# Projection and norm of token slice 0 inside the last pair of local attention, and feed-forward begun with that slice's tokens

**Profile.** How to read it: one execution, slowest core, us unless ns; L and a number is a source line. 1 busy time by engine, 2 the same in 40 slices (tenths; PEclk the granted TensorE clock), 3 DMA queues, 4 the chain that set the end, 5 groups by cost and what they waited for, 6 DMA issues and landing times.

```text
span 2477.2 us, 32022 instructions; the slowest of 8 cores (2457.4 to 2477.2 us)
## 1 busy us (share of the span) xinstructions
PE 2158.2 (87%) x9936; PEld 863.2 (35%) x9936; DVE 985.2 (40%) x1431; ACT 1180.3 (48%) x1461; POOL 781.6 (32%) x991
## 2 busy tenths in 40 slices
PE   4899999999988777776999999997778699999995
PEld 2422222222223432222444444442223244444443
DVE  4644444444415646656212222125665422222213
ACT  2169999999994226664231111014666333111100
POOL 2232222222204536566112511225555511321100
PEclk9899999999999889888999999999988799999996
DMA  8120000000015400020643465420002344445437
GB/s 212 26 44 9 10 1 9 10 1 1 16 54 111 157 5 13 5 39 1 98 61 54 71 101 77 95 42 9 9 5 39 55 69 65 77 75 77 82 60 246
DMA packets 59359, 135.73 MB, mean 55 GB/s; under 512 B 6464, under 2 KB 11072, under 8 KB 59200
## 3 DMA queue, kind: packets, MB, share of 16 engines
q0 software_dynamic: 45376, 84.95, 22.6%
q1 hardware_dynamic: 13824, 48.75, 6.1%
HBM read 201.83 MB, written 16.78 MB: 88 GB/s over the span
## 4 chain that ended last, share of the span: by engine, by line
PE 67%; ACT 10%; DMA 7%; issue 7%; DVE 5%; POOL 3%; DVEq 0%; SPq 0%; ACTq 0%; POOLq 0%
PE SC L1471 22%; PE CX L1543 6%; PE FL L1543 6%; PE CX L656 6%; PE SC L642 5%; ACT E L695 5%; PE FL L542 4%; PE FL L974 3%; PE SC L479 2%; PE CX L1147 2%; DMA x1s<-xt 2%; PE SC L938 2%; DMA wvo<-wv_r 2%; ACT Ei L1122 1%; PE SC L1111 1%
## 5 line engine op out<-in xcount | busy, mean ns | idle before, releaser
L1471 PE MATMUL SC<-hn,w 128*128 128x512 bf16 x2752 | 615.5, 386 | 47.5 <-ACT hn L1384 16.2
L695 ACT ACTIVATE E<-SC,negB 128x1024 bf16<-128x1024 f32 x512 | 538.8, 1118 | 24.1 <-PE SC L642 21.2
L1471 PEld LDWEIGHTS SC<-hn,w 128*128 128x128 bf16 x2752 | 272.0, 99 | 390.2 <-issue 78.2
L1485 ACT ACTIVATE gg<-SC,params 128x512 bf16<-128x512 f32 x168 | 115.2, 687 | 445.7 <-PE SC L1471 445.6
L1507 DVE SCALAR_TENSOR_TENSOR h<-SC,params,gg 128x512 bf16<-128x512 f32 (+1 forms) x176 | 131.9, 750 | 489.6 <-ACT gg L1485 480.4
L656 PE MATMUL CX<-E,va 128*128 128x512 bf16 x1024 | 304.2, 381 | 1.2 <-DVE CB L731 0.9
L642 PE MATMUL SC<-qT,kT 64*128 64x512 bf16 x1024 | 201.0, 386 | 39.0 <-ACT E L695 31.9
L1122 ACT ACTIVATE Ei<-SC,negBi 128x1024 bf16<-128x1024 f32 x144 | 154.0, 1083 | 68.1 <-PE SC L1111 67.6
L542 PE MATMUL FL<-hT,wqk 128*128 128x512 bf16 x512 | 178.9, 386 | 0.0
L578 POOL TENSOR_TENSOR sq<-qraw 128x512 bf16<-128x512 bf16 x64 | 66.5, 1038 | 350.1 <-DVE qraw L553 350.1
L1441 POOL DMA_DIRECT2D w<-w1g_t x84 | 44.8, 533 | 375.1 <-PE SC L1471 373.6
(11 more groups left out here) (142 smaller groups left out, 2578.6 us busy)
## 6 DMA issues: line engine op xcount, KB each, us to landing
w<-w_t POOLq DMA_DIRECT2D x64, 352.0 KB, 5.8
w<-w1a_t POOLq DMA_DIRECT2D x84, 256.0 KB, 4.9
w<-w1g_t POOLq DMA_DIRECT2D x84, 256.0 KB, 4.0
ctxT<-x SPq DMA_DIRECT2D x16, 512.0 KB, 18.3
xt<-x SPq DMA_DIRECT2D x16, 512.0 KB, 4.7
x1s<-xt SPq DMA_DIRECT2D x16, 512.0 KB, 5.5
xr<-x1s SPq DMA_DIRECT2D x16, 512.0 KB, 5.8
out<-xr SPq DMA_DIRECT2D x16, 512.0 KB, 6.6
```

Source lines behind the costliest of these rows:

```text
L695: e.activation(E[n % 4], SC[n % 2], AF.Exp, bias=negB[:, g % 2:g % 2 + 1], scale=0.125).then_inc(*ex.up(g, n))
L1471: m = e.matmul(ps, w1[slot][:, c * 128:(c + 1) * 128], hn[:, c, hf * 512:(hf + 1) * 512], start=c == 0, stop=c == 7)
L1485: e.activation(gg[hf], SC[1][:, hf * 512:(hf + 1) * 512], AF.Gelu, bias=b1g_sb[:, l, u:u + 1]).then_inc(*f_gl.up(l, ms, u, hf))
```

**Starting point.**

| | before |
|---|---|
| time, median of 3 (lowest to highest) | 2481.31 us (2475.65 to 2489.61) |
| the profiled execution's time | 2479.38 us |
| its span, slowest core | 2477.2 us |
| spans of the cores | 2457.4 to 2477.2 us |
| PE busy | 2158.2 us (87%) |
| ACT, DVE, POOL busy | 1180.3 us (48%), 985.2 us (40%), 781.6 us (32%) |
| chain that ended last | PE 67%, ACT 10%, DMA 7%, issue 7%, DVE 5%, POOL 3% |

**Computes.**

```python
def _layer(x, wqkv, qs, ksc, wo, lg, lb, w1, b1, w2, b2):
    ...
    o = local_attention(q, k, v)            # 8 heads of 64, window 512
    o = o.transpose(0, 2, 1, 3).reshape(b, n, INNER)
    x = x + o @ wo                          # projection, INNER = 512
    h = shift_token(x)
    mu = h.mean(-1, keepdims=True)
    var = h.var(-1, keepdims=True)
    h = (h - mu) / jnp.sqrt(var + 1e-05) * lg + lb
    h = h @ w1 + b1                         # 1024 -> 2 * 2730
    a, g = jnp.split(h, 2, axis=-1)
    h = a * jax.nn.gelu(g, approximate=False)
    x = x + h @ w2 + b2
    return x
```

**Patch.** Slice 0's projection begins one unit earlier (M = 62), the sums of its norm stand at M = 67 and 68, and centring, scaling and output of the norm begin at M = 69. Slice 1's projection moves to M = 69 to 71, in groups of 2, 3 and 3. After the pair TensorE does slice 2's projection, two half units of feed-forward on slice 0, the sums of slice 1's norm, half of slice 3's projection, a third half unit, the other half, and a fourth. Feed-forward takes the first four tiles for slice 0, then for slice 1, and the others as before. Every projection now uses the two banks FLB, where slices 2 and 3 had four. The norm of slices 0 and 1 has four buffers xc where it had two, the first 8 weight tiles have a slot each where there were 5 slots, the last pair has buffers of its own for exponentials and contexts (El, CAl, CBl, rdl) in the room of the value tiles of the other pairs, and the squares read the float32 values. The first w2 loads move from before the w1 loads to tiles 24 to 28 among them. The core of the diff:

```diff
+        last = contextlib.ExitStack()
+        El = [SB(f"El{i}", [128, 2, 512], BF16, last) for i in range(4)]
+        CAl = SB("CAl", [128, 512], F32, last); CBl = SB("CBl", [128, 512], F32, last)
+        rdl = SB("rdl", [128, 512], F32, last)
+        xc += [SB(f"xc{i}", [128, 512], F32, last) for i in (2, 3)]
+        last.close()
+        vi = SB("vi", [128, 4, NT, 3, 64], BF16, vst)
         cxi = SB("cxi", [128, 4, N], BF16, vst)
-        qi1 = SB("qi1", [128, N], BF16, vst); ki1 = SB("ki1", [128, N], BF16, vst)
-        wqi = [SB(f"wqi{i}", [128, 1024], BF16, vst) for i in range(3)]
+        more = contextlib.ExitStack()
+        w1 += [SB(f"w1_{i}", [128, 1024], BF16, more) for i in (5, 6)]
+        more.close()
+        qi1 = SB("qi1", [128, N], BF16, vst)
         wst = contextlib.ExitStack()
         qi0 = SB("qi0", [128, N], BF16, wst); ki0 = SB("ki0", [128, N], BF16, wst)
         wst.close()
         woi = SB("woi", [128, 4, 1024], BF16, vst)
+        more = contextlib.ExitStack()
+        w1 += [SB("w1_7", [128, 1024], BF16, more)]
+        more.close()
+        ki1 = SB("ki1", [128, N], BF16, vst)
...
+        def exps(M):
+            return (El if M >= 54 else Ei)[M % 4]
+        def ctx_bufs(p):
+            return (CAl, CBl, rdl) if p == 3 else (CAi, CBi, rdi)
...
-        WO_UNITS = {54 + 9 + i: [(0, 2 * i), (0, 2 * i + 1)] for i in range(4)}
-        WO_UNITS.update({54 + 14 + i: [(1, 2 * i), (1, 2 * i + 1)] for i in range(4)})
-        def wo_bank(s, c):
-            return FLB[c % 2] if s < 2 else BANK[c % 4]
+        WO_UNITS = {54 + 8 + i: [(0, 2 * i), (0, 2 * i + 1)] for i in range(4)}
+        WO_UNITS.update({54 + 15: [(1, 0), (1, 1)], 54 + 16: [(1, 2), (1, 3), (1, 4)],
+                         54 + 17: [(1, 5), (1, 6), (1, 7)]})
+        SUM_UNITS = {54 + 13: 0, 54 + 14: 1}
...
+            if s == 1 and c < 2:
+                e.wait_ge(*(ln_mu, ln_vr)[c].at(l, 0))
+            elif s or c >= 2:
+                e.wait_ge(*wi_add.at(*(l, s, c - 2) if c >= 2 else (l, s - 1, c + 6)))
             for p in range(4):
-                m = e.matmul(wo_bank(s, c), woi[:, p, c * 128:(c + 1) * 128],
+                m = e.matmul(FLB[c % 2], woi[:, p, c * 128:(c + 1) * 128],
                              cxi[:, p, s * 512:(s + 1) * 512], start=p == 0, stop=p == 3)
             m.then_inc(*wi_mm.up(l, s, c))
...
+        def act_iwo_cast(e, l, c):
+            e.wait_ge(*wi_add.at(l, 1, c))
+            e.copy(xb[:, c, 513:1025], xfT[:, c, 513:1025]).then_inc(*wi_xa.up(l, c))
...
+                    if M in SUM_UNITS:
+                        pe_ln_sums(e, l, 0, SUM_UNITS[M])
...
+                if M == 54 + 14:
+                    dve_ln_var(e, l, 0)
+                if M >= 54 + 16:
+                    dve_ln_scale(e, l, 0, M - 54 - 16)
...
-                if M >= 68:
-                    act_square(e, l, 0, 2 * (M - 68))
-                    act_square(e, l, 0, 2 * (M - 68) + 1)
-            act_irecip(e, l, 3, 3)
+                if 54 + 9 <= M < 54 + 13:
+                    act_square(e, l, 0, 2 * (M - 63))
+                    act_square(e, l, 0, 2 * (M - 63) + 1)
+                if M == 54 + 14:
+                    act_ln_rstd(e, l, 0)
+                if M == 54 + 17:
+                    act_ln_out(e, l, 0, 0)
...
-                    pool_iwo_cast(e, l, s, c)
-        ln_x2 = sem("ln_squared"); ln_sm = sem("ln_sums"); ln_mu = sem("ln_mean"); ln_ms = sem("ln_mean_sq")
+                    if s == 0:
+                        pool_iwo_cast(e, l, s, c)
+                if M >= 54 + 15:
+                    pool_ln_center(e, l, 0, M - 54 - 15)
...
+        def ln_xcb(ms, k):
+            return xc[k % (2 if ms else 4)]
...
         def pe_iwo_rest(e, l):
             for c in range(DC):
                 pe_iwo(e, l, 2, c)
-            pe_ln_sums(e, l, 0)
-            pe_ln_sums(e, l, 1)
-            for c in range(DC):
+            pe_ffn_unit(e, l, 0, 0)
+            pe_ffn_unit(e, l, 0, 1)
+            pe_ln_sums(e, l, 1, 0)
+            pe_ln_sums(e, l, 1, 1)
+            for c in range(4):
                 pe_iwo(e, l, 3, c)
+            pe_ffn_unit(e, l, 0, 2)
+            for c in range(4, 8):
+                pe_iwo(e, l, 3, c)
+            pe_ffn_unit(e, l, 0, 3)
         def dve_iwo_rest(e, l):
+            dve_ln_scale(e, l, 0, 2)
+            dve_ln_scale(e, l, 0, 3)
             dve_ictx_evict(e, l, 3, 3)
-            for c in range(DC):
+            for c in range(4):
                 dve_iwo_add(e, l, 2, c)
+                dve_ln_scale(e, l, 0, 4 + c)
             dve_ictx_scale(e, l, 3, 3)
-            dve_ln_var(e, l, 0)
+            for c in range(4, 8):
+                dve_iwo_add(e, l, 2, c)
+            dve_ffn_unit(e, l, 0, 0)
+            dve_ffn_unit(e, l, 0, 1)
             dve_ln_var(e, l, 1)
-            for c in range(DC):
+            for c in range(4):
                 dve_iwo_add(e, l, 3, c)
-                dve_ln_scale(e, l, 0, c)
-            for k in range(8, 16):
-                dve_ln_scale(e, l, 0, k)
+            for c in range(2):
+                dve_ln_scale(e, l, 0, 8 + c)
+            dve_ffn_unit(e, l, 0, 2)
+            for c in range(2, 6):
+                dve_ln_scale(e, l, 0, 8 + c)
+                dve_iwo_add(e, l, 3, 2 + c)
+            dve_ln_scale(e, l, 0, 14)
+            dve_ln_scale(e, l, 0, 15)
+            dve_ffn_unit(e, l, 0, 3)
         def act_iwo_rest(e, l):
-            for c in range(DC):
+            act_ln_out(e, l, 0, 1)
+            act_ln_out(e, l, 0, 2)
+            for c in range(4):
                 act_square(e, l, 1, c)
-            act_ln_rstd(e, l, 0)
+            act_ln_out(e, l, 0, 3)
+            act_irecip(e, l, 3, 3)
+            for c in range(4):
+                act_ln_out(e, l, 0, 4 + c)
+                act_iwo_cast(e, l, c)
+            for c in range(4, 8):
+                act_square(e, l, 1, c)
+            act_ffn_unit(e, l, 0, 0)
+            act_ffn_unit(e, l, 0, 1)
             act_ln_rstd(e, l, 1)
-            for k in range(16):
+            act_ln_out(e, l, 0, 8)
+            act_ln_out(e, l, 0, 9)
+            act_ffn_unit(e, l, 0, 2)
+            for k in range(10, 16):
                 act_ln_out(e, l, 0, k)
+            act_ffn_unit(e, l, 0, 3)
         def pool_iwo_rest(e, l):
-            for c in range(DC):
-                pool_iwo_cast(e, l, 2, c)
-            for c in range(DC):
-                pool_ln_center(e, l, 0, c)
-                pool_iwo_cast(e, l, 3, c)
+            for k in range(5, 8):
+                pool_w1(e, l, 0, k)
+            for k in range(3, 8):
+                pool_ln_center(e, l, 0, k)
+            for c in range(4, 8):
+                pool_iwo_cast(e, l, 1, c)
...
+        FFN_ORDER = ([(u, 0) for u in range(4)] + [(u, 1) for u in range(4)]
+                     + [(u, hf) for u in range(4, NU) for hf in range(2)],
+                     [(u, hf) for u in range(NU) for hf in range(2)])
+        def w1_slot(ms, k):
+            return k % 5 if ms else k if k < 8 else (k - 8) % 5
...
+            if ms == 0 and 5 <= k < 8:
+                e.wait_ge(*si_mm.at(l, 71))
+            elif ms == 0 and k >= 8 or ms and k >= 5:
+                v, h = divmod(k - (8 if ms == 0 and k < 13 else 5), 2)
...
+                e.wait_ge(*wi_mm.at(l, 3, 7))
+                e.wait_ge(*f_g.at(l, 0, 3, 1))
...
+        def pe_ffn_unit(e, l, ms, n):
+            u, hf = FFN_ORDER[ms][n]
+            for i, f in ((0, f_a), (1, f_g))[:1 if u == NU - 1 else 2]:
+                k = 2 * u + i
+                ps = SC[i][:, n % 2 * 512:(n % 2 + 1) * 512]
+                if hf == 0:
+                    e.wait_ge(*w1_sem(ms, k).at("w1", l, ms, k))
+                if n >= 2:
+                    e.wait_ge(*(f_h, f_gl)[i].at(l, ms, *FFN_ORDER[ms][n - 2]))
+                elif ms == 0:
+                    e.wait_ge(*ei.at(l, 71))
+                for c in range(DC):
+                    if u == 0 and i == 0:
+                        e.wait_ge(*hn_rdy.at(l, 2 * ms + hf, c))
+                    m = e.matmul(ps, w1[w1_slot(ms, k)][:, c * 128:(c + 1) * 128],
+                                 hn[:, c, hf * 512:(hf + 1) * 512], start=c == 0, stop=c == 7)
+                m.then_inc(*f.up(l, ms, u, hf))
...
+                for k in range(8, W1_TILES):
+                    pool_w1(e, l, ms, k)
+                    if k < 16:
+                        pool_iwo_cast(e, l, 2, k - 8)
+                    elif k < 24:
+                        pool_iwo_cast(e, l, 3, k - 16)
+                    elif k < 29:
+                        pool_w2(e, l, ms, k - 24)
+                    elif k == 29:
+                        e.wait_ge(*f_a.at(l, 0, 3, 1))
+                        e.memset(h2[:, NU - 1, :], 0.0).then_inc(*h2_z.up(l))
```

(94 more changed lines are left out.)

95 lines of the change are left out of this document (39 added, 56 removed).

**Effect.** Run time went down by 0.86%.

The change made the kernel faster by just under 1%. The ratio to the kernel before is 0.9914 (95% interval 0.9895 to 0.9933), and in a second measurement of the same kernel 0.9903 (0.9887 to 0.9920). On the 2481.31 us of before that is 2460 and 2457 us, 21 to 24 us less. (Some executions of either kernel have one die at a lower clock and take about 170 to 280 us longer; the ratios leave them out, while the median of the changed kernel's first measurement, 2679.72 us, is such a run.) The profiled execution took 2458.3 us, with a span of 2455.9 us on its slowest core.

A forecast was written before the change was run, and what follows sets the result against it. TensorE was taken to bound the kernel at 87% of its span. Of 28 us lost per layer, 11 to 13 come back as waits and 15 to 17 remain, about 31 us for both layers: 2451 us, range 2432 to 2472.

The forecast's parts named there:

- what comes back as waits: Around the projections and in the last pair: new waits take back 11 to 13 of the 28 us per layer.
- The main cause: Between last pair and feed-forward: TensorE mostly waits for the norm of slices 0 and 1; 22.7 us lost, 1150 to 1180.
- What was lost before: Between last pair and feed-forward, kernel before: about 28 us per layer, from 22.7, 3.75 idle and some 2 us.
- the wait for a weight tile: Same stretch before the change: some 2 us per layer waiting for a tile loaded in 13.88 us behind w2 loads.
- The last pair: Last pair of local attention: about 1 us more waiting per layer after the change.
- slice 2's projection: Behind the last pair: the projection takes 14 us instead of 6.9.
- The rest of the waits behind the pair: Around slice 3's projection: 3 to 5 us more waiting per layer.
- a scale at its mean of before: VectorE during the projections: often a scale of 1.06 us beside an add of 0.69 us per group of four matmuls.
- Two banks: All projections: having two banks, with VectorE's add and scale per group, adds waits; no separate size given.
- The other side: Last units through slice 3's projection: loses 18 us per layer against 15 gained, about 2487 us; slower by over 0.5%: 0.04.

The follow-up runs named there:

- the repetition: The changed kernel as it is, nothing altered, measured once more: ratio 0.9903 (0.9887 to 0.9920) to the kernel before.

**Why the prediction was right, and by how much it was off.**

The forecast was a gain of about 31 us, 2451 us, with 2432 to 2472 us as the range. The measured gain is 21 to 24 us (ratios 0.9914 and 0.9903). The direction and the mechanism were right; the gain was a quarter to a third smaller, because one term, what comes back as waits, was put too small.

**The main cause, shown.** Before the change TensorE mostly waited between local attention's last pair and feed-forward, because the norm of slices 0 and 1, 16 tiles through GpSimd, VectorE and ScalarE, ran there with little work for TensorE beside it. From 1150 to 1180 us it issued 34 matmuls, and the changed kernel issues 118. Two parts give the gain. The measure here is the stretch from local attention's first score to feed-forward's second product (411.9 us in either layer before, 399.3 to 401.6 us after). With the four early half units moved behind the norm of slice 1 it took 405.7 and 406.1 us, a loss of 4.2 to 6.4 us per layer. With slice 0's norm also taken out of the last pair it took 413.7 and 412.5 us, 8.0 and 6.4 us more. With both undone the kernel took 1.0011 times the time of before, so nothing of the gain was left in it.

How it divides between them is less firm. In both of those kernels all of feed-forward waits for slice 1's last norm output (5.3 us of idle TensorE in the first, 16.1 us in the second), which the kernel before does not do. In the second, slice 0's norm was done 35.1 us after the last context matmul and TensorE began feed-forward at 47.0 us. A kernel that starts on slice 0's tokens there, without hiding its norm in the pair, wasn't run; it could win part of the share that is put down to the hiding. For the same reason it isn't shown that the weight slots, the loads and the four buffers are worth nothing.

**What was lost before: right.** The forecast was about 28 us per layer. From the last context matmul to the second product there are 816 matmuls (64 of the projection, 64 of norm sums, 688 of feed-forward), 176.2 us at the pace of 32 in 6.91 us, and the stretch took 214.1 us. Feed-forward with everything ready loses 8.8 us of its own in such a stretch (164.3 us for 720 matmuls, 155.5 us at that pace, in the kernel with the half units moved). That leaves 29.1 us. The forecast comes so near partly by luck, since one of its terms, the wait for a weight tile, was too large (below).

**What comes back as waits: the term that was too small.** The forecast gave 11 to 13 us per layer. By the same count, with 800 matmuls in 196.9 us, 15.3 us remain behind the pair in the first layer. The last pair grew by 5.5 us, 3.5 of which are the 16 matmuls of slice 0's sums, so 2.0 us more are lost there where the forecast had about 1; the second layer and the repetition give 3.2 to 4.1. The largest miss is slice 2's projection: put at 14 us, it took 17.7 us in both layers (median over the cores), for 6.9 us of matmuls. The rest of the waits behind the pair, 4.5 us, is inside the 3 to 5 us of the forecast.

**Why that projection took so long.** The forecast priced a scale at its mean of before, 1.06 us. In the changed kernel the first scale between the adds took 4.62 to 4.64 us on all cores, because GpSimd did centrings and casts back to back until 1134.87 us, and the scale ended 0.54 us after that. Making the casts wait, and nothing else, cut the scale to 2.4 us and the projection to 15.9 us, and feed-forward's second product came 2.2 and 1.2 us sooner. TensorE's wait behind that scale fell from 4.13 to 1.06 us. Another wait, of 3.46 us for the first add, stayed as it was: two scales (1.75 us each, beside centrings) and the eviction of the last context stand ahead of that add, as read from the trace, and not tested alone.

**Two banks: not what holds the stretch.** The forecast put the added waits down to two banks for all projections and to VectorE's add and scale for each group of matmuls, and did not part the two. With four banks for slice 2, its projection took 15.0 us and its last add ended 1.4 us sooner, but feed-forward, which shares these banks and then had to wait for that add, began only 0.2 us sooner, and its second product came 1.0 and 1.9 us later. With two banks and VectorE's adds ahead of its scales the projection took 13.6 and 13.0 us, but TensorE then waited 3.9 us for the norm's output, and the second product came 1.3 and 2.1 us later. So VectorE's order sets the projection's length, and neither a shorter projection nor more banks shortened the stretch. That its limit is the norm's chain together with VectorE's share of it is the reading that fits both runs; no run took it apart further.

**The wait for a weight tile: overstated.** The forecast had 2 us in each layer. In the kernel before, this wait stood in the first layer only, on four of the eight cores, with 1.2 to 2.6 us.

**The other side.** The forecast's way to a slower kernel was slice 0's norm in the way of the last units, both banks held by VectorE's order, and a clock kept low through slice 3's projection by broken activity. The clock was granted at 0.66 in one window, 1130 to 1140 us, where TensorE issued 14 matmuls, at 1.00 in the next two, and at 0.83 in the one from 1160 us; before, it was 0.74, 0.67 and 0.50 over 30 us. So the clock was granted higher than before, not lower. The last pair did lose 2.0 to 4.1 us, and slice 2's projection took 17.7 us, but together that was less than what the change gave back.

**What to carry to other kernels.**

When a chain of small steps on three engines stands between two stages of matmuls, split it by data: one part of it can be hidden in the stage before, and the next stage can start on that part while the chain serves the other. Taken away one after the other, the early start cost 4 to 6 us per layer here and then the hiding 6 to 8. Work put beside a chain is worth less than its own length (13.8 us of matmuls gave 4 to 6 us), since it delays the chain: the norm of slice 1 was done 10.4 us later with the early half units, 6.9 us of it because its sums stood behind two of them on TensorE. Look at where the chain's own steps stand in the order of the engine that you fill.

An engine that is off the critical path and runs without a pause can hold the engine that is on it. More buffers allow such a run; no run here took the two added norm buffers back, so their part in it is not shown. Where a step of VectorE reads two operands from SBUF, look at what GpSimd does at that time, and give GpSimd's work that nobody needs yet a later place.

**What the runs showed of the hardware that was not expected.**

A scale on VectorE (128 x 512, float32, both operands in SBUF) took 0.67 to 0.69 us alone, 1.75 us where it took turns with centrings, and 4.62 to 4.64 us once in each layer. That one did not get its turn between two instructions of GpSimd: it waited through the rest of one centring (1130.15 to 1131.41 us), one more, and four casts of 0.61 us, and ended 0.54 us behind the last. With the casts made to wait it ended 0.55 us behind the last centring. An add with one operand in PSUM took 0.68 us in the middle of the same run.

Such a run does not always hold a scale. In its first part two scales got in behind the first and the second centring, with no gap on GpSimd: the first of them ended at 1127.38 us, 0.56 us behind the centring that ended at 1126.82 us, and the next centring took 1.70 us instead of 1.26. Then VectorE did two copies and an add, with the fourth centring begun before the add, and the scale after them got no turn. Why isn't shown.

The Trainium skill, page "SBUF — State Buffer", section "Who interferes with whom", says that a VectorE instruction with two SBUF inputs contends with a GpSimd instruction that reads SBUF, while one with at most one SBUF input, outside the 2-port modes, does not. The traces here agree with both, by the 4.64 and the 0.68 us. The same page of the Trainium skill, section "Summary: rules for kernel authors", says that of two such instructions the second to issue blocks until the first finishes. The two scales that took turns fit that, with a wait for one centring each (1.75 us). The long one does not: its wait was for a run of six instructions, and the measurement decides.
